# Attention on one core: the queries by a seven-product scheme from the fifth group on

**Profiler page.** How to read it: one execution, slowest core, us unless ns; L and a number is a source line. 1 busy time by engine, 2 the same in 40 slices (tenths; PEclk the granted TensorE clock), 3 DMA queues, 4 the chain that set the end, 5 groups by cost and what they waited for, 6 DMA issues and landing times. The chain is left out here.

```text
span 1626.7 us, 31056 instructions
## 1 busy us (share of the span) xinstructions
PE 1607.6 (99%) x8211; PEld 811.7 (50%) x8211; DVE 1135.8 (70%) x2343; ACT 963.9 (59%) x1445; POOL 643.4 (40%) x635
## 2 busy tenths in 40 slices
PE   8999999999999999999999999999999999999998
PEld 5454444544544544545545545445445445445454
DVE  6888877667667667667666676676676676676674
ACT  5766555655665565565565566556556656655653
POOL 2275423553434544334534335534335544312120
PEclk9999999999999999999999999999999999999999
DMA  8567665565455564455554555545545554554543
GB/s 238 95 124 145 122 110 93 97 130 120 84 105 109 104 130 89 90 125 104 119 96 88 125 118 100 104 90 110 106 94 97 103 117 83 107 87 77 114 93 78
DMA packets 628259, 175.73 MB, mean 108 GB/s; under 512 B 604545, under 2 KB 627201, under 8 KB 628225
## 3 DMA queue, kind: packets, MB, share of 16 engines
q1 hardware_dynamic: 628224, 175.32, 54.5%
HBM read 16.91 MB, written 8.39 MB: 16 GB/s over the span
## 5 line engine op out<-in xcount | busy, mean ns | idle before, releaser
L442 PE MATMUL ps<-probs_t,x_nat 128*128 128x512 f16 x3072 | 714.4, 379 | 0.1
L392 PE MATMUL ps<-x_turn,q_t 128*128 (+1 forms) x2688 | 643.8, 379 | 7.4 <-DVE q_t L944 2.6
L733 ACT ACTIVATE wqk<-score,exp_bias,exp_scale 128x1024 f16<-128x1024 f32 x256 | 316.9, 1238 | 345.8 <-DVE exp_bias L1019 345.7
L957 DVE TENSOR_TENSOR wqk<-score,wqk 128x1024 f16<-128x1024 f32 x256 | 322.7, 1261 | 280.0 <-ACT score L735 279.6
L442 PEld LDWEIGHTS ps<-probs_t,x_nat 128*128 (+1 forms) x3072 | 300.5, 98 | 349.3 <-issue 0.3
L392 PEld LDWEIGHTS ps<-x_turn,q_t 128*128 128x128 f16 x2688 | 261.4, 98 | 313.5 <-issue 9.0
L727 ACT ACTIVATE wqk<-ps 128x512 f32<-128x512 f32 x384 | 225.7, 588 | 277.0 <-PE ps L392 277.0
L1216 POOL TENSOR_TENSOR q_s<-q_s 128x256 f32<-128x256 f32 x63 | 51.0, 809 | 848.2 <-ACT q_s L714 848.2
L735 ACT ACTIVATE score<-score,exp_bias,exp_scale 128x1024 f32<-128x1024 f32 x256 | 314.6, 1229 | 0.0
L991 DVE CUSTOM_DVE_ANT_0 score<-wqk,ps 128x512 f32<-128x512 f32 x256 | 175.1, 685 | 69.7 <-ACT wqk L727 28.5
L991 DVE CUSTOM_DVE_ANT_0 score<-wqk,ps,row_max 128x512 f32<-128x512 f32 x256 | 190.6, 745 | 47.0 <-PE ps L392 24.3
(11 more groups left out here) (101 smaller groups left out, 745.0 us busy)
## 6 DMA issues: line engine op xcount, KB each, us to landing
probs_t<-wqk SPq DMA_TRANSPOSE x512, 3.1
x_res<-in_x_dram SPq DMA_DIRECT2D x7, 1024.0 KB, 5.7
out_dram<-x_res SPq DMA_DIRECT2D x7, 1024.0 KB, 4.6
wqk<-in_L_conv_W_qkv_dram SPq DMA_DIRECT2D x4, 512.0 KB, 7.7
wo<-in_x_dram SPq DMA_DIRECT2D x2, 1024.0 KB, 6.3
wv<-in_x_dram SPq DMA_DIRECT2D x2, 1024.0 KB, 6.6
x_res<-in_x_dram SPq DMA_DIRECT2D x2, 512.0 KB, 6.0
wv<-in_L_conv_W_qkv_dram SPq DMA_DIRECT2D x2, 512.0 KB, 4.9
```

Of the source, the lines that this page charges most:

```text
L392: mm = pe.matmul(ps[:, bank, :], q_t[:, half, l, left, u * P:(u + 1) * P], x_blocks(k, g, r, n, c), start=(begin and (l, r) == (0, 0)), st ...
L442: mm = pe.matmul(ps[:, Y_BANK + c, :], lhs, probs_t[:, half_of, r, j, :], start=(j == 0 and (l, r) == (0, 0)), stop=(j == JT - 1 and (l, r ...
L733: act.activation(probs_n[:, row, 0, :], score[:, row, :], ACT.Exp, bias=exp_bias[:, row:row + 1], scale=exp_scale[:, half:half + 1]).then_ ...
L957: dve.tensor_tensor(probs_n[:, row, 1, :], score[:, row, :], probs_n[:, row, 0, :], ALU.subtract).then_inc(probs_split, 1)
```

**Old kernel.**

- median of 3 runs: 1627.95 us (1627.42 to 1628.47)
- the profiled execution, its time and span: 1628.51 us, 1626.7 us
- granted TensorE clock: 0.998 of full speed
- busy, TensorE matmuls: 1607.6 us (99%)
- busy, VectorE: 1135.8 us (70%)
- busy, ScalarE: 963.9 us (59%)
- busy, GpSimd: 643.4 us (40%)

**Task.**

```python
xf = x.reshape(B, -1, C)                                # B = 8, 1024 tokens, C = 256, float32
qkv = jnp.einsum('bnc,cd->bnd', xf, W_qkv)              # 4 heads of width 256
q, k, v = jnp.split(qkv.reshape(B, -1, h, 3 * C), 3, axis=-1)
atten = jax.nn.softmax(jnp.einsum('bihd,bjhd->bijh', q, k) * C ** -0.5, axis=2)
res = jnp.einsum('bijh,bjhd->bihd', atten, v).reshape(B, -1, h * C)
return (jnp.einsum('bnd,dc->bnc', res, W_out) + b_out + xf).reshape(B, H, W, C)
```

**Patch.** From group 5 to the last one the queries of a group are made by the seven-product scheme too: seven products of three matmuls each, of 256 columns. They are spread over the three gaps of the first unit and the first gap of the second, in two PSUM banks; ScalarE copies the running sum three times (`q_run`), VectorE joins four blocks (`q_join`). The scheme needs sums of A's blocks: GpSimd makes them (`c_sums`), ScalarE and VectorE split them into a new tile `a_c`. The split output weights `m_w` now lie in the memory of `wo`, and later images are looked through for their maximum in another buffer at other times. The weighing of values is shared out differently over the gaps, and the second split of the output side (`y_part(f - 2, 1)`) comes later. Groups 1 to 4 keep `q_bank`.

```diff
+A_TOP = 2.0 ** 12
...
+FIRST_SEVEN = 5
+AS2, AS3, AS4, AS1 = range(4)
 PRODUCT = {"1": 1, "2": 2, "6": 3, "5": 4, "7": 5, "4": 6, "3": 7}
 COPY = {"u1": 1, "u2": 2, "u3": 3}
+Q_COPY = {"u1": 0, "u2": 1, "u3": 2}
...
-        m_w = sb("m_w", [P, 2 * ASIZE], F16)
+        a_c = sb("a_c", [P, 2 * ASIZE], F16)
...
-        spread = sb("spread", [P, 6, P], F32)
+        spread = sb("spread", [P, 2, P], F32)
+        a_spare = sb("a_spare", [P, BANK], F32)
...
+        def late_quarter(i):
+            return x_nat[:, 4 + i].rearrange("p l b q -> p (l b q)").bitcast(F32)
+        a_raw = [late_quarter(2), a_spare[:], stage_flat[:, BANK:2 * BANK], wqk[:, 1, HEADS - 1, :]]
+        a_sums = [a_raw[0], a_raw[1], late_quarter(3), a_raw[3]]
+        m_w = wo[:].rearrange("p s c -> p (s c)").bitcast(F16)
+        seen = {b: m_raw for b in range(SLOTS, B)}
...
-            def see_next(b, first_half):
-                sp.wait_ge(maxima_taken, first_half)
+            def see_next(b):
+                if b == SLOTS:
+                    sp.wait_ge(m_split, HEADS)
+                else:
+                    sp.wait_ge(maxima_taken, 2 * (b - 2))
                 sp.sem_inc(sp_begun, 1)
                 see_image(b)
@@ -295,9 +317,11 @@
                 if early:
                     sp.wait_ge(a_made, HEADS)
+                turn_unit(2 * k, 0, 0, early)
+                if first and k == 2:
+                    see_next(5)
                 if first and k == 3:
-                    see_next(7, 8)
-                turn_unit(2 * k, 0, 0, early)
+                    see_next(7)
                 turn_unit(2 * k, 0, 1, early)
                 if prep and not early:
                     if first and k == 1:
@@ -307,17 +331,14 @@
                 if early:
                     sp.wait_ge(m_made, HEADS)
+                turn_unit(2 * k + 1, 1, 0, early)
+                if first and k == 1:
+                    see_next(4)
                 if first and k == 2:
-                    see_next(6, 6)
-                turn_unit(2 * k + 1, 1, 0, early)
+                    see_next(6)
                 turn_unit(2 * k + 1, 1, 1, early)
                 if first and k == 1:
                     turn_quarter(k, i, par)
-                if early:
-                    see_image(4)
-                if first and k == 1:
-                    sp.wait_ge(m_split, HEADS)
-                    see_image(5)
             def turn_image(b, prep, loads):
...
+            def seven(g):
+                return g - FIRST_SEVEN
+            def q_product(k, half, name):
+                bank, o, left, (t, n, c) = {
+                    "1": (0, 0, (a_w, 0), (0, 0, 0)), "2": (0, 1, (a_w, 2), (0, 0, 1)),
+                    "6": (0, 0, (a_c, AS2), (1, 0, 1)), "5": (1, 0, (a_c, AS1), (1, 0, 0)),
+                    "7": (0, 0, (a_c, AS3), (1, 1, 0)), "4": (1, 1, (a_w, 3), (1, 1, 1)),
+                    "3": (1, 0, (a_c, AS4), (0, 1, 1))}[name]
+                head = (k % HEADS) * (CT * C)
+                par = ((k // HEADS) % 2) * (4 * 4 * BANK)
+                for l, r in parts():
+                    rhs = x_turn[:].rearrange("p a n c q -> p (a n c q)")[
+                        :, bass.ds(par + ((((2 * t + r) * 2 + n) * 2 + c) * BANK + half * 2 * P), 2 * P)]
+                    mm = pe.matmul(ps[:, Q_BANK + bank, o * 2 * P:(o + 1) * 2 * P],
+                                   left[0][:, bass.ds(head + (l * ASIZE + left[1] * P), P)], rhs,
+                                   start=(name in ("1", "5") and (l, r) == (0, 0)), stop=((l, r) == (1, 0)),
+                                   skip_group_check=True)
+                mm.then_inc(qp_made, 1)
...
+                g = f + 1
+                sevens = not (first_image and k < 2) and not (last and half)
                 if first:
                     pe.wait_ge(q0_split, 1)
                 elif u == 0:
@@ -505,10 +555,28 @@
                 score_product(k, half, u, "2", C_BANK, A12, (0, 0, 1), True)
                 k_of = k if half else k - 1
-                if u == 0 and later:
+                if u == 0 and sevens:
+                    if first_image and k == 2:
+                        pe.wait_ge(a_split, k + 1 + half)
+                        pe.wait_ge(c_split, 2 + half)
+                    if first_image and k == 3 and half:
+                        pe.wait_ge(c_split, HEADS)
+                    if half and not last_image:
+                        pe.wait_ge(x_landed, 32 * (k - 1))
+                    pe.wait_ge(added, GT * (f - 2) - 1)
+                    q_product(k + half, 1 - half, "1")
+                    q_product(k + half, 1 - half, "2")
+                    weigh_tiles(k - 1, half, (4, 5, 6), 0)
+                elif u == 0 and later:
                     for t in (2, 3):
                         mm = weigh(k - 1, half, t, 0)
                     mm.then_inc(y_made, 1)
+                if u == 1 and sevens:
+                    pe.wait_ge(q_joined, 4 * seven(g) + SUM["21"])
+                    q_product(k + half, 1 - half, "3")
...
+                if u == 0 and sevens:
+                    weigh_tiles(k - 1, half, (7,), 0).then_inc(y_made, 1)
+                    weigh_tiles(k - 1, half, (4, 5), 1)
+                    pe.wait_ge(q_joined, 4 * seven(g) + SUM["11"])
+                    q_product(k + half, 1 - half, "6")
+                    pe.wait_ge(added, 1 + GT * (f - 2))
+                    q_product(k + half, 1 - half, "5")
+                elif u == 0 and later:
                     for t in (2, 3):
                         mm = weigh(k - 1, half, t, 1)
                     mm.then_inc(y_made, 1)
@@ -569,7 +646,12 @@
                     pe.wait_ge(y_split, 2 * (f - 2) + 2)
                     if first_image:
                         pe.wait_ge(m_split, k)
-                    pe.wait_ge(q_copied, 2 * (2 * PAIRS) if last and half else 2 * (f + 1) + 2)
+                    if first_image and k == 1:
+                        pe.wait_ge(q_copied, 2 * (f + 1) + 2)
+                    if first_image and k == HEADS - 1 and half:
+                        pe.wait_ge(column_read, 6)
+                    if last and half:
+                        pe.wait_ge(q_joined, 4 * seven(f + 1))
                     out_bank(k - 1, 0)
                 if u == 1 and (later or half):
                     weigh(k_of, 1 - half, 0, 1)
@@ -591,27 +673,29 @@
                 if not later and half and u == 0:
                     pe.wait_ge(m_kept, 2)
                     m_product(5, 3)
+                elif u == 0 and sevens:
+                    pe.wait_ge(qu_copied, 3 * seven(g) + COPY["u2"])
+                    q_product(k + half, 1 - half, "7")
+                    q_product(k + half, 1 - half, "4")
+                    weigh_tiles(k - 1, half, (6, 7), 1).then_inc(y_made, 1)
                 elif u == 0 and not (last and half):
                     if later:
                         pe.wait_ge(added, 1 + GT * (f - 2))
                     if first:
                         pe.wait_ge(wv_kept, 2)
-                    if first_image and half and k < HEADS - 1:
+                    if half:
                         pe.wait_ge(a_split, k + 2)
-                    if first_image and k == 1 and not half:
+                    if k == 1 and not half:
                         pe.wait_ge(column_read, 5)
-                    if half and later and not last_image:
-                        pe.wait_ge(x_landed, 32 * (k - 1))
                     q_bank(k + half, 1 - half, 0, Q_BANK)
                     q_bank(k + half, 1 - half, 1, Q_BANK + 1)
                 if u == 1 and (later or half):
                     weigh(k_of, 1 - half, 1, 1)
                 if u == 1 and later:
-                    if first_image and k == HEADS - 1 and half:
-                        pe.wait_ge(column_read, 6)
+                    if sevens:
+                        pe.wait_ge(q_joined, 4 * seven(g) + SUM["12"])
                     out_bank(k - 1, 1)
...
+            def c_part(h, sums):
+                o = h * CT * C
+                act.wait_ge(c_summed, sums)
+                act.activation(a_c[:, o:o + CT * C], a_sums[h], ACT.Copy,
+                               scale=col(a_base(h) + 3)).then_inc(c_high, 1)
...
+            def q_run(g, name):
+                s7 = g - FIRST_SEVEN
+                act.wait_ge(qp_made, 7 * s7 + {"u1": PRODUCT["2"], "u2": PRODUCT["6"], "u3": PRODUCT["7"]}[name])
+                if name == "u1":
+                    act.wait_ge(q_split, g)
+                act.activation(q_s[:, Q_COPY[name], :], ps[:, Q_BANK, 0:2 * P], ACT.Copy,
+                               scale=Q_DOWN).then_inc(qu_copied, 1)
...
+                if u == 0 and sevens:
+                    q_run(f + 1, "u1")
                 copy(m, "u2", "6", 1, "12")
                 if first:
                     keep_a(3, 4)
@@ -793,8 +901,12 @@
                     keep_m(2, 4)
                 if u == 0 and later:
```

(164 more changed lines are left out.)

**Effect.** Run time went up by 7.9%.

| | before | after |
|---|---|---|
| median of 4 runs | 1628.21 us (1627.42 to 1629.60) | 1757.43 us (1755.23 to 1758.64) |
| ratio to before | | 1.0791 (1.0772 to 1.0810) |
| span of the profiled execution | 1626.7 us | 1756.4 us |
| a steady group, start of one query split to the next, mean of 48 | 24.62 us | 26.84 us |

A forecast was written before the change was run, and what follows sets the result against it. TensorE was taken to bound the kernel, with a floor of 1610 us; 59 groups gaining 0.18 us each (10.6 us), less 1 to 2 us for the first image, gave about 1618 us, range 1609 to 1638.

The forecast's parts named there:

- Narrow matmuls are cheaper per group: TensorE's query projection: 21 narrow matmuls take 2.29 us instead of 2.59, 0.30 us less in each of 59 groups, 17.7 us.
- The third query product, the first in the second gap between score products, would meet a late join of VectorE: Second gap: product due at 820.3, VectorE's first-pair join done near 822.0; left so, TensorE would stand 1.7 us.
- The loop through this wait closes at about 24.5 us: Steady group through the new wait: estimated about 24.5 us against 24.3 of matmuls; taken as 24.45, 10.6 us gained.
- An earlier start of GpSimd helps: Second unit: GpSimd starting earlier was counted among what holds the loop at about 24.5 us; no size of its own.
- The first image costs 1 to 2 us more: First image: second weights cost ScalarE and VectorE four passes each, GpSimd sixteen small sums; 1 to 2 us allowed.
- The strongest way to slower: Loop closes at 24.9 us, TensorE standing 0.57 us per group at joins, first image loses 4: 1648 us; slower overall 0.18.

**Why the prediction was wrong.**

The forecast was 1618 us, a gain of 10 us; the kernel took 1757.4, a loss of 129.

- **Narrow matmuls are cheaper per group.** It was said: 21 of 256 columns in 2.29 us for 12 of 512 columns in 2.59, a gain of 0.30 us a group. The price of a flowing narrow matmul was right: twelve of the output product still take 1.3 us. But in none of the kernels did the group get shorter than the 24.62 us of before. With both causes below removed it took 24.69, and 0.38 us lay around two short runs of narrow matmuls: 0.55 us for three that should take 0.33, and 0.81 for six that should take 0.65. The sum took 0.18 us a group as the gain, where 24.62 to its 24.45 is 0.17; that is under 1 us of the total.
- **The third query product, the first in the second gap between score products, would meet a late join of VectorE.** Right in place, though less long: it was said that TensorE would stand 1.7 us there if nothing else moved, and it stood 64.4 us in 59 groups, 1.1 us each.
- **The loop through this wait closes at about 24.5 us.** This is the step that failed, an estimate that no row gave and that stood in the sum as 24.45. The group took 26.84 us. The forecast held the wait against slack that VectorE had in a loop of before (0.58 and 0.49 us) and did not walk through what stands behind the wait. After the join TensorE still has to run six narrow matmuls and the next score product, then ScalarE copies, and only then can VectorE join again. So the distance between two score joins of VectorE (it adds the copied sum to the other bank and takes the row maximum) grew from 1.88 to 3.75 us, and it lies on the loop join, exponentials, split, join that the next wait comes from. Nothing in such a loop is hidden by a busy TensorE. With ScalarE's first copy and VectorE's first join moved ahead, into time that VectorE idled, and no work removed, that distance fell to 2.15 us, the group to 25.32 us and the kernel to 1669.3 us. **This order is the main cause: 88 of the 129 us.** The work that VectorE gained, four joins of 0.42 us a group, was still there.
- **An earlier start of GpSimd helps.** It was counted as a gain and was a loss. The sums of the queries began earlier, so GpSimd's cast of them to float16 (1.68 us) began 0.28 us before VectorE's split of the probabilities and VectorE took 2.47 us instead of 1.27; before, VectorE was first and the cast took the 2.45. With the cast held back until the split has begun the kernel took 1725.1 us, 32 us less, at 26.22 us a group. By the Trainium skill, "SBUF — State Buffer", section "Who interferes with whom", a VectorE instruction with two inputs in SBUF contends with a GpSimd instruction that reads SBUF, and the order of issue decides which of the two blocks. The traces agree in both orders: the split takes 2.47 us when the cast is first and 1.23 when the split is, with the cast going from 1.68 to 2.68.
- **The first image costs 1 to 2 us more.** It was 3.6 us up to the fourth query split, a small term, and not a firm one: one trace each, and in the five later kernels, which do the same work up to there, this split started anywhere from 120.00 to 123.64 us.
- **The strongest way to slower** named the right place, TensorE at the joins, but with a loop of 24.9 us and 1648 us. The mechanism is that of the larger cause; the size was too small by a factor of eight: 0.28 us over the 24.62 of before against 2.22 measured, 1.52 of which went with the order of the copy and the join alone.

With both causes taken out at once the kernel took 1635.0 us, 0.4% over before. So 122 of the 129 us are accounted for by the order of one copy and one join, and by which of VectorE and GpSimd goes first. What holds this kernel at 24.69 us a group is only partly settled. Moving the last query product behind TensorE's four waits cleared one gap, and the kernel took 1637.2 us at the same 24.69 us; time came back around the first query products, which stand behind a wait for VectorE's additions. VectorE's query split waits 0.49 us for GpSimd's cast in both, which points to that loop, and so does the time from the start of that split to the start of the weighing behind the first query products, 6.11 us with and without the gap; but no run removed this wait with the rest in place.

**What to carry to other kernels.**

Before splitting work into a chain that passes between engines, walk the new loop once, hop by hop, with a start time for each instruction: what is behind a wait on TensorE (the rest of the gap, the product, the copy, the join) counts in full if the next wait depends on it. A join placed where its engine idles, and one placed some 4 us later behind a busy stretch, cost the same work and differed here by 1.5 us a group. If VectorE and GpSimd both read SBUF, ask which starts first: an earlier GpSimd can slow the engine that matters.

**What the runs showed of the hardware.**

Narrow matmuls do not hide what TensorE has to issue between them. Twelve in a row take 1.31 us, 0.109 each. But three matmuls of one query product, with four waits and some address instructions of TensorE behind them, took 0.55 us up to the next matmul: two distances of 0.109 and a last one of 0.34. With the same waits moved ahead of them, under 512-column matmuls, that last distance was 0.109 too and the three took 0.32 us. In that kernel the six that start once VectorE's additions are done, with TensorE waiting, stood 0.12 to 0.17 us apart. Moving the waits gave no time back in all, so this is shown as a local gap, not as a cause of the time.

Sums on GpSimd collide too: one of 256 columns took 1.71 us instead of 0.73 while VectorE split the first row, and that split took 1.47 us instead of 1.23.

The size of these collisions follows from when each instruction begins. If the second instruction had to wait for all of what is left of the first, VectorE's split behind the cast would take 1.68 - 0.28 + 1.23 = 2.63 us, and the cast behind the split 1.27 - 0.35 + 1.68 = 2.60 in the kernel before and 1.23 - 0.08 + 1.68 = 2.83 with the cast held back. These are estimates; measured were 2.47, 2.45 and 2.68, each time 0.15 or 0.16 less. So nearly all of the overlap is lost to the one that comes second.
